# Attention and expert layer: token dispatch by one slot one-hot per token and rank, weights gathered with the rows

### What is the reference?

```python
logits = xt @ gate_w.T                                   # 4096 x 16
scores = sqrt(softplus(logits))
_, idx = top_k(scores + gate_b, 2)
w = take_along_axis(scores, idx, axis=1)
w = w / sum(w, axis=1, keepdims=True)
e = idx.reshape(-1)
onehot = one_hot(e, 16)
pos = sum(onehot * (cumsum(onehot, axis=0) - 1), axis=1)
valid = pos < 128
buf = zeros((16, 128, 256)).at[e, where(valid, pos, 0)].add(x_pairs)
out = einsum('eci,edi->ecd', silu(einsum('ecd,eid->eci', buf, W1)) * einsum('ecd,eid->eci', buf, W3), W2)
y = (out[e, posc] * (w.reshape(-1) * valid)[:, None]).reshape(T, 2, 256).sum(axis=1)
shared = (silu(xt @ Ws1.T) * (xt @ Ws3.T)) @ Ws2.T
x = x + y + shared
```

### What was edited?

VectorE takes over the residual additions of all blocks and the H products of blocks 2 to 7 from GpSimd; it reads the down product straight from its banks, and ScalarE's copies go away. A token's slot with each of its two experts becomes one one-hot over 128 slots, multiplied with a tile that holds the tile's number and the position at the expert's column. Slots that stay empty are filled by a product of their own. The weights are stored beside the rows Z in HBM and come with the gather. Half of the gate products moves into the pipeline's last step. The down product of block 6 now stands ahead of the first expert's transposes.

```diff
-        z_rows = nc.dram_tensor("z_rows", [TOK, D], f32).ap()
+        z_rows = nc.dram_tensor("z_rows", [TOK, D + E], f32).ap()
 # sync
+                if m == 1:
+                    sp.wait_ge(weighed, 1)
+                    sp.dma_start(z_rows.rearrange("(n p) c -> p n c", p=P)[:, :, D:D + E],
+                                 WD[:, :].rearrange("p (n e) -> p n e", e=E)).then_inc(w_stored, 16)
 # gpsimd
-            block_h(2, 0)
-            block_res(1, False)
-            block_h(3, 1)
-            weight_rest(0)
...
             for e in range(E):
-                if e and WRING + e < E:
-                    gather(WRING + e)
+                if e and WRING + e - 1 < E:
+                    gather(WRING + e - 1)
 # scalar
-            def block_dn(m):
-                act.wait_ge(dn_done, m + 1)
-                after(act, res_done, m * 2)
-                for k in range(2):
-                    act.activation(DS[:, k, :], B[3 + k][:, :], ACT.Copy).then_inc(dn_copied, 1)
...
+            act.wait_ge(mask_done, 1)
+            act.activation(RV[:, :, 1, :], HOT[:, :, :].rearrange("p r (n e) -> p (r n) e", e=E), ACT.Identity,
+                           bias=0.0, scale=rc[:, RC["pos"]:RC["pos"] + 1]).then_inc(pos_hot, 1)
 # tensor
             def block_down(m, q):
-                if m == BLOCKS - 1:
-                    pe.wait_ge(late_h_done, 2)
+                if m < 2:
+                    pe.wait_ge(early_h_done, m * 2 + 2)
                 else:
-                    pe.wait_ge(h_done, m * 2 + 2)
...
-                    after(pe, dn_copied, m * 2)
+                    pe.wait_ge(h_done, m * 2 - 2)
+                after(pe, res_done, m * 2)
...
+            def places():
+                pe.wait_ge(mask_done, 1)
+                pe.matmul(B[5][:, :], trib[:, :], ME[:, :], start=True, stop=False)
+                pe.wait_ge(scan_done, 1)
+                pe.matmul(B[5][:, :], onesb[:, :], SE_n[:, :], start=False, stop=True)
...
+            def fills():
+                pe.wait_ge(fill_hot, 1)
+                for e in range(E):
+                    last = pe.matmul(B[6][:, E + e:E + e + 1], OHF[:, e, :], posb[:, :], start=True, stop=True, skip_group_check=True)
...
             def dispatch(c):
...
+                for g in range(c * 16, c * 16 + 16):
+                    last = pe.matmul(B[7][:, 0:2 * E], OH[:, g, :], RV[:, g, :, :].rearrange("p v e -> p (v e)"),
+                                     start=(g == 0), stop=(g == 2 * TILES - 1))
...
             block_down(2, 0)
-            prefix()
+            places()
             block_gu(4)
             block_down(3, 1)
             block_gu(5)
-            dispatch(0)
+            fills()
             block_down(4, 0)
-            dispatch(1)
+            for c in range(4):
+                dispatch(c)
             block_gu(6)
-            dispatch(2)
-            dispatch(3)
             block_down(5, 1)
-            lists()
             block_gu(7)
...
+            block_down(BLOCKS - 2, 0)
             expert_t(0, 0)
-            block_down(BLOCKS - 2, 0)
             expert_gu(0, 0)
             block_down(BLOCKS - 1, 1)
 # vector
+            def h(m, q):
+                dve.wait_ge(silu_done, m * 4 + 4)
+                dve.wait_ge(dn_done, m - 1)
+                for c, n in ((0, IA), (1, IB)):
+                    dve.tensor_tensor(H[0:n, q, c, :], GA[0:n, q, c, :], UA[0:n, q, c, :], ALU.mult).then_inc(h_done, 1)
+
+            def res(m):
+                dve.wait_ge(dn_done, m + 1)
+                if m >= 2:
+                    dve.wait_ge(res_stored[m % 2], 32 * (m // 2))
+                for k in range(2):
+                    dve.tensor_tensor(OUTB[:, m % 2, k, :].rearrange("p (j c) -> p j c", j=2),
+                                      B[3 + k][:, :].rearrange("p (j c) -> p j c", j=2),
+                                      X[:, m * 4 + 2 * k:m * 4 + 2 * k + 2, :], ALU.add).then_inc(res_done, 1)
...
+            dve.tensor_tensor_scan(SE_n[:, :], anew[:, :], ME[:, :], 0.0, ALU.mult, ALU.add).then_inc(scan_done, 1)
...
+            dve.tensor_tensor(te(WD[:, :]), te(WD[:, :]), per_tile(wsum[:, :]), ALU.mult).then_inc(weighed, 1)
+            res(1)
+            h(3, 1)
+            dve.wait_ge(placed, 1)
+            link(dve.tensor_tensor(T2[:, :, :].rearrange("p r (n e) -> p r n e", e=E),
+                                   HOT[:, :, :].rearrange("p r (n e) -> p r n e", e=E), per_rank(en(B[5][:, :])), ALU.mult))
...
+            link(dve.tensor_reduce(slot[:, :], T2[:, :, :].rearrange("p r (n e) -> p (r n) e", e=E), AX.X, ALU.add))
...
+            h(4, 0)
+            for e in range(E):
+                ins = dve.tensor_scalar(OHF[:, e, :], iotab[:, :], fpos[:, e:e + 1], None, ALU.is_equal)
+            ins.then_inc(fill_hot, 1)
+            dve.tensor_tensor(RV[:, :, 0, :].rearrange("p (r n) e -> p r n e", r=2), HOT[:, :, :].rearrange("p r (n e) -> p r n e", e=E),
+                              rcc("tile", TILES).unsqueeze(1).unsqueeze(3).to_broadcast([P, 2, TILES, E]), ALU.mult)
             for c in range(4):
...
+                for g in range(c * 16, c * 16 + 16):
+                    ins = dve.tensor_scalar(OH[:, g, :], iotab[:, :], slot[:, g:g + 1], None, ALU.is_equal)
+                ins.then_inc(hot_done, 1)
+                if c == 1:
+                    res(2)
+            h(5, 1)
+            dve.wait_ge(filled, 1)
+            link(dve.tensor_tensor(vacant[:, :], vacant[:, :], B[6][:, E:2 * E], ALU.mult))
+            res(3)
+
             dve.wait_ge(dispatched, 4)
...
+            dve.tensor_tensor(idx[:, :], sums[:, 0:E], vacant[:, :], ALU.add).then_inc(lists_done, 1)
+            res(4)
...
+            h(BLOCKS - 2, 0)
+            res(BLOCKS - 3)
+            h(BLOCKS - 1, 1)
+            res(BLOCKS - 2)
             xe(0, 0)
-            late_res(1)
             he(0, 0)
-            late_res(2)
+            res(BLOCKS - 1)
```

More of the change, by code:

```diff
@@ L124, in xattn_moe_kernel @@
         W2 = keep(ff, "W2", [P, WRING, 2, D], f32)
-        XG = keep(ff, "XG", [P, WRING, D], f32)
+        XG = keep(ff, "XG", [P, WRING, D + E], f32)
         GB = keep(ff, "GB", [P, E], f32)
-        RW = [keep(ff, f"RW{i}", [P, TILES * E], f32) for i in range(7)]
-        RS = [keep(ff, f"RS{i}", [P, TILES], f32) for i in range(4)]
-        MB = keep(ff, "MB", [P, TILES * E], bf16)
+        NT = TILES * E
+        KEY, ABS, EX, LG, SR, SC, WD = (keep(ff, f"RW{i}", [P, NT], f32) for i in range(7))
@@ L130, in xattn_moe_kernel @@
+        best = keep(ff, "best", [P, TILES], f32)
+        wsum = keep(ff, "wsum", [P, TILES], f32)
+        EQ = keep(ff, "EQ", [P, NT], bf16)
+        HOT = keep(ff, "HOT", [P, 2, NT], bf16)
+        ME = keep(ff, "ME", [P, NT], bf16)
+        SE_n = keep(ff, "SE_n", [P, NT], bf16)
+        anew = keep(ff, "anew", [P, NT], f32)
         trib = keep(ff, "trib", [P, P], bf16)
         onesb = keep(ff, "onesb", [P, P], bf16)
-        cnt = keep(ff, "cnt", [P, E], f32)
-        slot_i = keep(ff, "slot_i", [P, TILES * E], i32)
@@ L134, in xattn_moe_kernel @@
[L134 to L152, removed]
+        iotab = keep(ff, "iotab", [P, P], bf16)
+        posb = keep(ff, "posb", [P, 1], bf16)
+        T2 = keep(ff, "T2", [P, 2, NT], f32)
+        slot = keep(ff, "slot", [P, 2 * TILES], f32)
+        OH = keep(ff, "OH", [P, 2 * TILES, P], bf16)
@@ L153, in xattn_moe_kernel @@
+        RV = keep(ff, "RV", [P, 2 * TILES, 2, E], bf16)
+        fpos = keep(ff, "fpos", [P, E], f32)
+        OHF = keep(ff, "OHF", [P, E, P], bf16)
+        vacant = keep(ff, "vacant", [P, E], f32)
+        sums = keep(ff, "sums", [P, 2 * E], f32)
         idx = keep(ff, "idx", [P, E], i32)
-        wslot = keep(ff, "wslot", [P, E], f32)
         XE = keep(ff, "XE", [P, 2, 2, P], f32)
@@ L238, in xattn_moe_kernel @@
         exp_done, ln_done, sqrt_done = sem("exp_done"), sem("ln_done"), sem("sqrt_done")
[L239 to L247, removed]
+        mask_done, scan_done, placed, weighed = sem("mask_done"), sem("scan_done"), sem("placed"), sem("weighed")
+        fill_hot, filled, pos_hot, hot_done, dispatched, lists_done = (
+            sem("fill_hot"), sem("filled"), sem("pos_hot"), sem("hot_done"), sem("dispatched"), sem("lists_done"))
+        gu_done, silu_done, early_h_done, h_done, dn_done, res_done = (
+            sem("gu_done"), sem("silu_done"), sem("early_h_done"), sem("h_done"), sem("dn_done"), sem("res_done"))
+        w_stored = sem("w_stored")
         res_stored = [sem(f"res_stored{i}") for i in range(2)]
-        late_stored = [sem(f"late_stored{i}") for i in range(LATE)]
         w_in = [sem(f"w_in{i}") for i in range(WRING)]
@@ L327, in _ @@
             out_v = out.rearrange("(n j p) c -> n p j c", j=2, p=P)
-            def store_res(n, k, slot, stored):
-                sp.dma_start(out_v[n * 2 + k, :, :, :], OUTB[:, slot, k, :].rearrange("p (j c) -> p j c", j=2)).then_inc(stored, 16)
-            with sp.Fori(0, BLOCKS - LATE) as n:
```

(157 more changed lines are left out.)

149 lines of the change are left out of this document (23 added, 126 removed).

### Where does the old version spend its time?

How to read it: one execution, slowest core, us unless ns; L and a number is a source line. 1 busy time by engine, 2 the same in 40 slices (tenths; PEclk the granted TensorE clock), 3 DMA queues, 4 the chain that set the end, 5 groups by cost and what they waited for, 6 DMA issues and landing times.

```text
span 402.9 us, 9860 instructions
## 1 busy us (share of the span) xinstructions
PE 341.8 (85%) x2990; PEld 231.9 (58%) x2990; DVE 280.8 (70%) x836; ACT 198.0 (49%) x415; POOL 209.6 (52%) x278
## 2 busy tenths in 40 slices
PE   7499899999999999999999999919799976777850
PEld 5377677777777777777753444405355655555620
DVE  5969999999999999987331999999942332323120
ACT  2667787788778777878547453433302100000000
POOL 4566556655765575565125354956633054455441
PEclk9979999999999999999999999978999988888585
DMA  7708411111111101111103601110103466666422
GB/s 168 206 2 243 117 33 31 20 32 31 32 20 32 31 19 33 31 32 34 35 27 86 191 26 45 54 52 0 52 2 120 152 164 161 159 159 154 98 26 26
DMA packets 46196, 29.57 MB, mean 73 GB/s; under 512 B 25440, under 2 KB 43152, under 8 KB 46176
## 3 DMA queue, kind: packets, MB, share of 16 engines
q1 hardware_dynamic: 43104, 25.12, 22.9%
q0 software_dynamic: 3072, 4.20, 6.1%
HBM read 18.81 MB, written 10.49 MB: 73 GB/s over the span
## 4 chain that ended last, share of the span: by engine, by line
DVE 24%; issue 20%; PE 17%; POOL 16%; DMA 16%; ACT 3%; POOLq 1%; SPq 1%; DVEq 0%; ACTq 0%
DMA out<-YE,idx 14%; POOL QKT L387 6%; POOL rstd L377 5%; DVE OBV L1144 4%; POOL XH L366 3%; PE PS L754 3%; PE PS L810 2%; POOL KBD L225 2%; PE PS L809 2%; PE PS L743 2%; DMA pickf<-const_pick 2%; DVE OA L1134 1%; PE PS L879 1%; PE PS L688 1%; PE PS L728 1%
## 5 line engine op out<-in xcount | busy, mean ns | idle before, releaser
L366 POOL TENSOR_TENSOR XH<-XH,zero 128x128 f32<-128x128 f32 x64 | 28.0, 459 | 56.8 <-ACT XH L499 56.8
L469 POOL DMA_INDIRECT out<-YE,idx x16 | 25.3, 1582 | 50.9 <-DMA out<-YE,idx 31.3
L754 PE MATMUL PS<-ZT,WS 128*112 128x512 f32 (+1 forms) x96 | 43.5, 596 | 0.0
L377 POOL TENSOR_TENSOR rstd<-var_in,neghalf 128x3 f32<-128x3 f32 (+2 forms) x40 | 31.0, 775 | 24.0 <-DVE negmean L987 18.9
L1022 DVE TENSOR_REDUCE MX<-PS 128x16 bf16<-128x1024 f32 x32 | 38.9, 1216 | 6.4 <-PE PS L710 6.3
L632 ACT ACTIVATE SE<-PS 112x128 f32<-112x128 f32 x16 | 4.4, 277 | 71.7 <-PE PS L879 71.7
L688 PE MATMUL PS<-QKT,KBD 64*128 64x128 f32 x512 | 38.1, 289 | 0.0
L743 PE MATMUL PS<-WO,OT 128*128 128x256 f32 x128 | 36.2, 405 | 0.5 <-issue 0.5
L387 POOL TENSOR_TENSOR QKT<-rp 128x384 f32<-128x384 f32 x32 | 32.8, 1025 | 4.2 <-PE PS L696 1.8
L536 ACT ACTIVATE PT<-PS 128x1024 f32<-128x1024 f32 x32 | 32.2, 1008 | 4.0 <-PE PS L696 4.0
L688 PEld LDWEIGHTS PS<-QKT,KBD 64*128 64x128 f32 x512 | 31.9, 191 | 2.2
(11 more groups left out here) (162 smaller groups left out, 787.6 us busy)
## 6 DMA issues: line engine op xcount, KB each, us to landing
W<-w SPq DMA_DIRECT2D x16, 352.0 KB, 3.4
z_rows<-Z SPq DMA_DIRECT2D x32, 128.0 KB, 1.7
out<-OUTB SPq DMA_DIRECT2D x16, 256.0 KB, 2.2
VBD<-ctx SPq DMA_DIRECT2D x128, 8.0 KB, 2.0
X<-x SPq DMA_DIRECT2D x1, 2048.0 KB, 11.8
W<-w SPq DMA_DIRECT2D x16, 112.0 KB, 3.4
X<-x SPq DMA_DIRECT2D x1, 1024.0 KB, 6.9
W<-w SPq DMA_DIRECT2D x16, 64.0 KB, 3.6
```

Source lines behind the costliest of these rows:

```text
L366: pool.tensor_tensor(hs[:, :, 1 - h, :], xs[:, :, h, :], zero[:, :].unsqueeze(1).to_broadcast([P, 16, 8]), ALU.add).then_inc(swap_done, 1)
L377: pool.tensor_tensor(rstd[:, q, lo:hi], var_in[:, q, lo:hi], neghalf[:, lo:hi], ALU.pow).then_inc(rstd_done, 1)
L754: last = pe.matmul(B[bank][0:hi - lo, :], WS13[:, c, lo:hi], ZT[:, c, cols], start=(c == 0), stop=(c == 1))
```

### What were the times without the change?

| what | value |
|---|---|
| time, median of 3 runs | 405.0 us (404.0 to 405.95) |
| profiled execution, own time | 405.61 us |
| its span | 402.9 us |
| TensorE matmul busy | 341.8 us (85%) |
| VectorE busy | 280.8 us (70%) |
| ScalarE busy | 198.0 us (49%) |
| GpSimd busy | 209.6 us (52%) |
| scatters (out<-YE,idx) in the chain that ended last | 14% of the span |

### What was expected?

Sixteen serial scatters bound the end, so the first one sets it; down products waiting for VectorE's residuals put it near 326.5 us, 5 us later than before. With gather cost and 2-byte savings about cancelling, it predicted 410 us, range 402 to 416.

### What happened to the run time?

Slower: a run takes 8.4% more time than it did.

The kernel after the change takes 442.88 us (median of 4 runs, 436.81 to 445.25) against 404.5 us: slower, ratio 1.0844, 95% interval 1.0742 to 1.0946. The profiled execution took 445.25 us, 1.5% over the mean of the two shorter runs (436.81 and 440.64 us) that the ratio rests on, so a gain of a few us that is read against its trace can come out smaller in the ratios. Its span is 443.4 us.

What follows compares the result with a forecast made beforehand.

Steps and rivals of the forecast that it cites:

- The direction: For the whole kernel, the prediction was slower, at 410 us, with chance 0.68; faster had 0.20.
- the residual behind routing work: In the expert stage, each down product waits for the previous block's residual, which stands behind routing work in VectorE's program order.
- a wait of some 11 us for block 3: Ahead of block 3's down product, TensorE was to stand some 11 us until a residual was done, at 269.5 us.
- The one-hots: On VectorE, sixteen filling and 32 slot one-hots were to take 0.10 to 0.13 us each.
- the dispatch products: On TensorE, after block 3's residual wait, the dispatch was estimated at 4.5 us; with a down product it ended at 294.
- The small gain that was expected of 2-byte steps: Cheaper 2-byte steps were to give back about as much as one more gather costs, perhaps 0.4 us.
- the price of TensorE's work behind a wait: In the expert stage, TensorE's work was priced at 5.4 us per gate/up and 4.9 us per down product.
- the second residual: On VectorE, after mask, scan and weights end near 246 us, this residual was to be done at 247 us.
- One more gather among the scatters: In the stretch of scatters at the kernel's end, one more gather was to add perhaps 0.4 us.
- The prediction's counter-case: One-hots at 0.06 us and VectorE steps saving 3 us more start the expert stage 4 us earlier: 401 us; faster had chance 0.20.

### Why was the prediction wrong?

**The main cause.** The change made VectorE free the two banks of the down product, in program order, behind routing work. TensorE therefore stood 24.0 us in three waits for residuals, and after the waits it ran at about half its clock. With the residuals of three blocks moved earlier in VectorE's order, and nothing else, the ratio to the kernel before fell from 1.0844 to 1.0138 (409.05 us), and the first scatter started at 311.36 in place of 353.24 us. Of those 41.9 us up to 5.8 are a milder start that this run happened to have; the other 36 are the waits and the clock behind them. The clock's share was seen by itself: with the waits left where they are but filled with useless products, the granted clock was 1.00 and the first scatter came 17.5 us earlier, at 335.70 us. Of that 4.7 us were won by the time the down product of block 2 began, and 12.8 us behind the waits for residuals.

**The direction and this mechanism were forecast.** The prediction named the residual behind routing work as the thing that holds the down products. It gave a wait of some 11 us for block 3, and its sum implies one of 4.7 us for block 4 (up to 279.8 for TensorE's own work, 284.5 for the residual); measured were 13.87 and 4.70 us, and 5.46 us for block 2. The one-hots were counted at 0.10 to 0.13 us and took 0.165 (32 in 5.27 us), some 2.4 us more for 48 of them; the dispatch products were estimated at 4.5 us and took 1.9, which gave as much back. The small gain that was expected of 2-byte steps was not seen: a 128x512 step took 0.69 us in either type, and the mask's transposed write 2.42 us.

**The step that failed: the price of TensorE's work behind a wait.** Every down product was entered at 4.9 us and every gate/up at 5.4 us, read from a stage in which TensorE had hardly waited and the granted clock was 1.00. With four waits the granted clock was 0.73 from 215 to 266 us and 0.63 from 266 to 320 us. Four down products took 9.0 to 9.2 us and one gate/up 8.0, and three more gate/ups were partly slow (6.52, 7.11 and 5.80 us). The lower of the two levels, 1.2 of 2.4 GHz, is what 9.17 against 4.92 us shows. The forecast put the first scatter at 326.5 us and it came at 353.24, 26.7 us later. Of these, 9.7 us had been lost when the second residual, that of block 1, was done (forecast 247, measured 256.74; see the start of the stage, below). Of the other 17.0 us the three down products behind the residuals' waits make 12.8 (three times 9.17 less 4.92) and the three gate/ups 3.2. The prediction counted a wait of 11 us and did not ask what TensorE's pace would be after it. The Trainium skill, "TensorE: Matmul & The Clock Gate", section "HAM oscillation — how this bites in real kernels", describes such a cycle, in which a wait for data lets the clock drop and the next burst starts slow. The trace agrees: the down product behind the 5.46 us wait took 9.17 us, and those behind filled waits took 4.9 us.

**A term that was missed: the start of the stage.** The wait for the routing constants and the gate's bias moved ahead of VectorE's first copy, which needs neither. The copy began at 221.65 us when the bias had landed, TensorE stood 3.53 us, and the first down product and gate/up ran slow. With the wait back behind the copies, block 1's residual was done by 248.22 us, close to the forecast 247, and the first scatter came 6.9 us earlier (346.36 us), while the ratio, 1.0779 (1.0705 to 1.0853), can't be told from that of the change by itself. The forecast had no such term.

**A term that was mis-sized: the gathers.** One more gather among the scatters was counted at 0.4 us. What mattered was that each gather now followed the scatter of the expert four before its own, where it had followed that of five before, since the weight was read from the gathered rows until the very end of an expert; so gather, expert and scatter came to wait for one another. From the first scatter to the end it took 89 to 94 us in the four profiles that have this order, 82.7 and 81.3 us in the two that give the gather its expert of lead back, and 81.2 in the kernel before. The size is some 7 us with the lead alone given back (82.7 us, its first scatter at 352.72, against 89.1 to 90.2 in the three profiles with a first scatter after 335 us), and up to 12.3 us where the first scatter comes early (93.6 against 81.3, two kernels that differ in the wait for the bias too).

**What is not the cause: the dispatch by rank.** With the residuals early, the gathers early and the bias wait late, but the same dispatch, the kernel took 388.04 us, ratio 0.9613 (0.9538 to 0.9688) to the kernel before, and its first scatter started 16.4 us earlier (305.31 against 321.72). So the rest of the change, put in a better order, is a gain; how much of it is the dispatch and how much the other parts, such as the gate products moved into the pipeline's last step, was not separated. The prediction's counter-case, 401 us if the one-hots issue at 0.06 us and VectorE's steps save 3 us more, was a smaller gain for another reason: its terms come to 5 or 6 of the 9 us that lie between an expert stage 5 us later and one 4 us earlier, and the one-hots took 0.165 us.

### What carries over to other kernels?

When the freeing of a bank moves from an idle engine to a busy one, write down for each product of TensorE which instruction frees its bank and what stands ahead of that instruction in its engine's program; here moving three residuals up took the ratio from 1.0844 to 1.0138. Price TensorE's work behind every new wait at the slow durations as well, since in the kernel after the change each of four waits of 3.5 to 13.9 us was followed by a down product of 9.0 to 9.2 us in place of 4.9. When a late reader is added to a ring buffer, check how many steps ahead its next load is issued: one step less cost some 7 us here, and a copy of one column gave it back.

### What did the runs show of the hardware that was not expected?

- A wait does not always cost the same clock. In the kernel before, TensorE stood 9.03 us and only the next sixteen dispatch products were slow (3.67 against 2.35 us); the down product right behind them was at 4.9 us. In the kernel after, 3.53 us of waiting were followed by a down product of 9.0 and a gate/up of 8.0 us, and with only the residuals moved earlier 3.46 us of waiting by 5.9 and 5.4 us, although the program is the same up to there. What makes the difference was not tried.
- VectorE's routing steps on 2-byte tiles with a broadcast or a mixed operand were not faster than on fp32 tiles: 0.69 us for 128x512 in both. The transposed 2-byte write of the mask took 2.42 us for the same count of elements.
- The same routing step of VectorE (line 1093, two inputs, 128x512, fp32) took 0.69 us in the kernel before at 234.63 us, while GpSimd was idle, and 1.64 us at 241.07 us, while GpSimd was adding a residual. In the kernel after GpSimd is idle there, and the like steps took 0.68 to 0.69 us. That GpSimd is the reason was not tried by itself.
- The 64 narrow dispatch products took 1.89 us in all, in place of four groups of 16 wide ones of 2.34 to 3.67 us each before.
